# Attention with four heads of one query tile as the unit of work, in place of four query tiles of one head

## The diff under test

The unit becomes one query tile with its four heads beside each other, so 8 units of 1 to 8 key blocks take the place of 4 units of 4 and 4 of 8; every `T` and `PV` is 512 columns wide, and the output product of a tile needs only that tile's unit. Q, the sums, the spread rows, the divided sums and the weights (`pbuf`) are held in rings, placed anew in SBUF, with waits for the ring places; all five orders are written anew. The wait of attention for the last stores of the gates (`g_out`) moves from ScalarE's first `T` to VectorE's first `S`. The projection, the scores' matmul shapes and the output product's matmuls stay.

```diff
-QT = 4
-UNITS = 2 * REP
+UNITS = NST
 HALF = NST // 2
 HEAD_RING = 4
+Q_RING = 6
+SUM_RING = 4
+ROW_RING = 3
+A_RING = 4
 PT_RING = 3
+PBUF_HALF = 32
 HIDDEN = 3.0e38
 
 
 def blocks_of(u):
 
-    return QT * (u // REP + 1)
+    return u + 1
 
 
 def blocks_before(u):
-    return sum(blocks_of(v) for v in range(u))
+    return u * (u + 1) // 2
 
 
 BLOCKS = blocks_before(UNITS)
+
+
+def weight_blocks(n, h):
+
+    it, u = divmod(n, UNITS)
+    here, there = (0, PBUF_HALF) if it % 2 == 0 else (PBUF_HALF, 0)
+    if u < 3:
+        at = here + REP * blocks_before(u) + h * (u + 1)
+    elif u == 4:
+        at = there + 16 + 5 * h if h < 3 else here + 24
+    else:
+        at = (there if u in (3, 6) else here) + h * (u + 1)
+    return range(at, at + u + 1)
+
+
+def last_held(n, h):
+
+    for m in range(n - 1, -1, -1):
+        if any(set(weight_blocks(m, g)) & set(weight_blocks(n, h)) for g in range(REP)):
+            return m
+    return None
 
 
 def order(text):
...
 PE_ORDER = order("""
-T0.0 T0.1 S1.3 PV7.7< qkv6 PV0.0 T0.2 T0.3 S2.0 PV0.1 qkv7 S2.1 PV0.2 PV0.3 T1.0 T1.1 out4< S2.2 S2.3 out5< S3.0
-PV1.0 T1.2 T1.3 S3.1 out6< PV1.1 S3.2 turn4 T2.0 turn5 out7< S3.3 PV1.2 PV1.3 T2.1 T2.2 turn6 qkv0> PV2.0 PV2.1
-S4.0 T2.3 T3.0 turn7 PV2.2 qkv1> S4.1 PV2.3 T3.1 T3.2 S4.2 PV3.0 S4.3 T3.3 PV3.1 S5.0 PV3.2 PV3.3 S5.1 T4.0 T4.1
-S5.2 qkv2> PV4.0 T4.2 T4.3 S5.3 qkv3> PV4.1 PV4.2 T4.4 T4.5 out0 PV4.3 PV4.4 T4.6 T4.7 PV4.5 S6.0 S6.1 PV4.6
-PV4.7 S6.2 turn0> T5.0 T5.1 out1 S6.3 PV5.0 turn1> T5.2 T5.3 PV5.1 out2 PV5.2 T5.4 T5.5 PV5.3 S7.0 PV5.4 T5.6
-T5.7 PV5.5 S7.1 T6.0 PV5.6 S7.2 PV5.7 T6.1 T6.2 turn2> out3 PV6.0 PV6.1 T6.3 T6.4 PV6.2 S7.3 turn3> T6.5 PV6.3
-T6.6 PV6.4 PV6.5 S0.0> S0.1> T6.7 T7.0 PV6.6 S0.2> PV6.7 T7.1 S0.3> T7.2 PV7.0 PV7.1 T7.3 T7.4 PV7.2 S1.0> S1.1>
-T7.5 PV7.3 PV7.4 T7.6 T7.7 PV7.5 S1.2> qkv4> qkv5> PV7.6
+T0.0 S2.1 qkv5 PV7.6< S2.2 PV7.7< S2.3 out6< PV0.0 T1.0 T1.1 turn3 qkv6 S3.0 PV1.0 T2.0 T2.1 S3.1 S3.2 out7<
+S3.3 PV1.1 turn4 T2.2 qkv7 S4.0 PV2.0 T3.0 turn5 S4.1 PV2.1 PV2.2 S4.2 T3.1 T3.2 S4.3 PV3.0 S5.0 PV3.1 T3.3 S5.1
+out0 S5.2 PV3.2 T4.0 T4.1 turn6 PV3.3 out1 S5.3 T4.2 T4.3 S6.0 S6.1 PV4.0 S6.2 PV4.1 T4.4 T5.0 PV4.2 PV4.3 S6.3
+T5.1 T5.2 qkv0> PV4.4 qkv1> out2 PV5.0 T5.3 T5.4 PV5.1 PV5.2 PV5.3 T5.5 T6.0 turn7 qkv2> PV5.4 PV5.5 T6.1 T6.2
+S7.0 qkv3> S7.1 out3 PV6.0 S7.2 PV6.1 T6.3 T6.4 S7.3 PV6.2 PV6.3 T6.5 turn0> T6.6 out4 S0.0> S0.1> PV6.4 S0.2>
+T7.0 turn1> T7.1 PV6.5 PV6.6 S0.3> S1.0> out5 T7.2 T7.3 PV7.0 PV7.1 S1.1> PV7.2 S1.2> T7.4 T7.5 S1.3> PV7.3
+turn2> T7.6 qkv4> PV7.4 S2.0> PV7.5 T7.7
 """)
...
@@ -683,28 +705,29 @@
         minus_one = sb("minus_one", [P, 1])
         eps_col = sb("eps_col2", [P, 1])
         touched = sb("touched2", [P, 1])
-        least = sb("least", [P, 2, QT])
-        lsum = sb("lsum", [P, 2, QT])
-        linv = sb("linv", [P, 2, QT])
+        least = sb("least", [P, SUM_RING, REP])
+        lsum = sb("lsum", [P, SUM_RING, REP])
+        linv = sb("linv", [P, SUM_RING, REP])
         heads = sb("heads", [P, HEAD_RING, QK_COLS])
         rotated = sb("rotated", [P, QK_COLS])
 
+        woT = sb("woT", [P, 2, REP, DIM], F32R)
         v_high = sb("v_high", [P, 2, HALF, D], F32R)
-        pbuf = sb("pbuf", [P, 2, sum(QT + t + 1 for t in range(QT)) * P])
-        q = sb("q", [P, 2, REP, S], F32R)
-        lb = sb("lb", [P, 2, QT * P])
-        pT = sb("pT", [P, PT_RING, 2, QT * P], F32R)
-        aT = sb("aT", [P, 2, REP, QT * P], F32R)
+        q = sb("q", [P, 2, REP, Q_RING, P], F32R)
+        yacc = sb("yacc", [P, NST, DIM])
+        pT = sb("pT", [P, PT_RING, 2, REP * P], F32R)
+        aT = sb("aT", [P, 2, REP, A_RING, P], F32R)
+        lb = sb("lb", [P, ROW_RING, REP * P])
+
+        pbuf = sb("pbuf", [P, 2 * PBUF_HALF, P])
         xt = sb("xt", [P, 2, 2, KC, P], F32R)
         xg = sb("xg", [P, 2, 2, DIM])
-        yacc = sb("yacc", [P, NST, DIM])
-        woT = sb("woT", [P, 2, REP, DIM], F32R)
 
         mask = rotated[:, 0:P]
 
         s_ps = ctx.enter_context(nc.psum_tensor("s_ps", [P, 2, S], F32))
-        t_ps = ctx.enter_context(nc.psum_tensor("t_ps", [P, 2, QT * P], F32))
...
                 if kind == "spread":
                     u, = a
                     n = unit_count(it, u)
-                    if n >= 2:
-                        sp.wait_ge(alo_done, n - 1)
-                    sp.wait_ge(l_out, 16 * (n + 1))
-                    sp.dma_start(lb[:, u % 2, :], l_rows[u].rearrange("(o n) -> o n", o=1).to_broadcast([P, QT * P])).then_inc(lb_in[u % 2], 16)
+                    if n >= ROW_RING:
+                        sp.wait_ge(alo_done, n - ROW_RING + 1)
+                    sp.wait_ge(l_out[n % SUM_RING], 16 * (n // SUM_RING + 1))
+                    sp.dma_start(lb[:, n % ROW_RING, :], l_rows[u].rearrange("(o n) -> o n", o=1).to_broadcast([P, REP * P])).then_inc(lb_in[n % ROW_RING], 16)
                 if kind == "load" and finishes(it):
                     i, = a
                     k = result_count(it, i)
...
                 if kind == "turn":
                     n, = a
-                    act.wait_ge(turned, tile_count(it, n) + 1)
+                    k = tile_count(it, n)
+                    if k >= Q_RING:
+                        act.wait_ge(s_done, s_count(0, k - Q_RING, REP - 1) + 1)
+                    if n >= HALF and it > 0:
+                        act.wait_ge(s_done, s_count(it - 1, UNITS - 1, REP - 1) + 1)
+                    act.wait_ge(turned, k + 1)
                     src = s_ps[:, slot, 0:QK_COLS].rearrange("p (h t) -> p h t", t=P)
-                    act.copy(q[:, 0, :, n * P:(n + 1) * P], src[:, 0:REP, :])
+                    act.copy(q_place(it, n, 0), src[:, 0:REP, :])
                     act.copy(k_place(it, n, 0), src[:, REP, :]).then_inc(qkhi_done, 1)
                 if kind == "S":
-                    u, t = a
+                    u, h = a
                     n = unit_count(it, u)
-                    if t == 0 and n >= 2:
-                        act.wait_ge(linv_done, n - 1)
-                    act.wait_ge(least_done, s_count(it, u, t) + 1)
-                    act.activation(weights(u, t, 0, cols(t, u)), weights(u, t, 0, cols(t, u)), ACT.Exp,
-                                   bias=least[:, u % 2, t:t + 1], scale=-1.0,
-                                   accum_out=lsum[:, u % 2, t:t + 1]).then_inc(exp_done, 1)
+                    if h == 0 and n >= SUM_RING:
+                        act.wait_ge(linv_done, n - SUM_RING + 1)
+                    act.wait_ge(least_done, s_count(it, u, h) + 1)
+                    act.activation(weights(it, u, h), weights(it, u, h), ACT.Exp,
+                                   bias=least[:, n % SUM_RING, h:h + 1], scale=-1.0,
+                                   accum_out=lsum[:, n % SUM_RING, h:h + 1]).then_inc(exp_done, 1)
                 if kind == "a":
                     u, = a
-                    if u == 0 and it > 0:
-                        act.wait_ge(out_done, it * NST)
-                    if u == REP:
-                        act.wait_ge(out_done, it * NST + QT)
-                    act.wait_ge(raw_a_done, unit_count(it, u) + 1)
-                    act.copy(by_tile(aT[:, 0, u % REP, :]), sums_row(u)).then_inc(ahi_done, 1)
+                    n = unit_count(it, u)
+                    if n >= A_RING:
+                        act.wait_ge(out_done, n - A_RING + 1)
+                    act.wait_ge(raw_a_done, n + 1)
+                    act.copy(aT[:, 0, :, u % A_RING, :], sums_row(it, u)).then_inc(ahi_done, 1)
 
         def dve_program(dve):
             dve.wait_ge(consts_ready, 1)
...
                 if kind == "S":
-                    u, t = a
+                    u, h = a
                     n = unit_count(it, u)
-                    if t == 0 and n >= 2:
-                        dve.wait_ge(pt_turned, last_block(it, u - 2) + 1 if u >= 2 else last_block(it - 1, UNITS + u - 2) + 1)
-                    dve.wait_ge(s_done, s_count(it, u, t) + 1)
-                    dve.tensor_tensor_reduce(weights(u, t, 0, cols(t, u)), s_ps[:, slot, 0:cols(t, u)],
-                                             hide[:, NST * P - cols(t, u):], 1.0, HIDDEN, ALU.add, ALU.min,
-                                             accum_out=least[:, u % 2, t:t + 1]).then_inc(least_done, 1)
+                    if n == 0 and h == 0:
+                        for t in range(TPG):
+                            dve.wait_ge(ffn.g_out[t], 16 * (TG + 1))
+                    if h == 0 and n >= SUM_RING:
+                        dve.wait_ge(exp_done, s_count(0, n - SUM_RING, REP - 1) + 1)
+                    held = last_held(n, h)
+                    if held is not None:
+                        dve.wait_ge(pt_turned, last_block(0, held) + 1)
+                    dve.wait_ge(s_done, s_count(it, u, h) + 1)
+                    dve.tensor_tensor_reduce(weights(it, u, h), s_ps[:, slot, 0:cols(u)], hide[:, NST * P - cols(u):],
```

(117 more changed lines are left out.)

15 lines of the change are left out of this document (7 added, 8 removed).

## What the kernel has to compute

```python
x = L0_attn_x
xn = _layernorm(x, axis=-1)
# attention: q, k, v = split(xn @ w_qkv.T)
q = _layernorm(q, qn_g, qn_b); k = _layernorm(k, kn_g, kn_b)
q = q * cos + _rotate_half(q) * sin
k = k * cos + _rotate_half(k) * sin
k = jnp.repeat(k, 4, axis=1); v = jnp.repeat(v, 4, axis=1)
scores = einsum('bhqd,bhkd->bhqk', q, k) / sqrt(128)
scores = where(causal, -inf, scores)
attn = einsum('bhqk,bhkd->bhqd', softmax(scores), v)
s = einsum('bsd,od->bso', attn.transpose(0, 2, 1, 3).reshape(b, s, 2048), w_o)
# feed-forward: quantised weights, (wq - 128) * scale
g = silu(down(silu(gate(xn)) * up(xn)))
x = x + s * g
```

## Where the time went without the edit

| | before |
|---|---|
| median of 3 runs | 1386.73 us (1386.39 to 1388.9) |
| the profiled execution | 1386.28 us, span 1384.5 us |
| TensorE matmul (PE) busy | 1319.7 us, 95% |
| TensorE weight load (PEld) busy | 1130.6 us, 82% |
| VectorE (DVE) busy | 1018.0 us, 74% |
| ScalarE (ACT) busy | 781.2 us, 56% |
| GpSimd (POOL) busy | 567.9 us, 41% |
| PE share of the chain that ended last | 80% (DVE 13%) |
| granted TensorE clock, mean | 0.986 of full speed |

### One profiled run, no edit

One profiled execution on the slowest core, in us unless ns is written; L12 is line 12 of the kernel. 1 busy time (PEld: TensorE's weight loads), 2 busy tenths in 40 slices (PEclk: granted clock), 3 DMA queues, 4 the chain that ended last, 5 costly groups with the idle time before them and its releaser, 6 DMA issues.

```text
span 1384.5 us, 21206 instructions
## 1 busy us (share of the span) xinstructions
PE 1319.7 (95%) x7270; PEld 1130.6 (82%) x7270; DVE 1018.0 (74%) x2571; ACT 781.2 (56%) x1764; POOL 567.9 (41%) x601
## 2 busy tenths in 40 slices
PE   5999999995899999999999999999999999999996
PEld 4777888874788888888888888788888888888884
DVE  6845453136878688878978897988788868987874
ACT  5734343233665656666666655575666565666751
POOL 1222222234743365244526442644265245525411
PEclk9999999997999999999999999999999999999999
DMA  7558775410530252136116433650263126211233
GB/s 233 171 191 296 277 261 199 104 42 0 153 114 9 84 157 93 27 99 184 32 32 167 121 94 94 173 165 12 61 161 107 28 66 186 66 31 47 92 101 97
DMA packets 117453, 160.15 MB, mean 116 GB/s; under 512 B 18528, under 2 KB 68192, under 8 KB 116832
## 3 DMA queue, kind: packets, MB, share of 16 engines
q1 hardware_dynamic: 117344, 158.77, 37.9%
HBM read 120.86 MB, written 37.88 MB: 115 GB/s over the span
## 4 chain that ended last, share of the span: by engine, by line
PE 80%; DVE 13%; issue 2%; DMA 2%; ACT 1%; POOL 1%; SPq 0%; POOLq 0%; DVEq 0%; ACTq 0%
PE s_ps L1161 14%; PE a_ps L1185 13%; PE s_ps L1141 11%; PE gu L520 11%; PE y_ps L1200 11%; PE t_ps L1174 8%; PE s_ps L1142 6%; PE y L535 5%; PE s_ps L1149 2%; DVE pT L1085 2%; DVE pbuf L1078 2%; DVE stats L1032 1%; DVE heads L1051 1%; DVE heads L1058 1%; DVE heads L1064 1%
## 5 line engine op out<-in xcount | busy, mean ns | idle before, releaser
L1002 ACT CAST pT<-t_ps 128x512 fp32r<-128x512 f32 (+3 forms) x384 | 175.2, 480 | 150.9 <-PE t_ps L1174 148.7
L1141 PE MATMUL s_ps<-wT,xt 128*128 128x512 f32 x672 | 237.8, 395 | 0.2 <-DVE v_low L1025 0.2
L1085 DVE TENSOR_TENSOR pT<-t_ps,pT 128x512 fp32r<-128x512 f32 (+3 forms) x384 | 200.9, 548 | 44.8 <-ACT pT L1002 42.7
L1078 DVE CUSTOM_DVE_ANT_0 pbuf<-s_ps,hide 128x256 f32<-128x256 f32 (+7 forms) x256 | 190.6, 751 | 39.7 <-PE t_ps L1174 20.9
L990 ACT ACTIVATE pbuf<-pbuf,least 128x256 f32<-128x256 f32 (+7 forms) x256 | 199.4, 781 | 9.2 <-DVE least L1078 9.2
L1161 PE MATMUL s_ps<-k_low,q 128*128 128x512 f32 (+3 forms) x768 | 196.4, 370 | 7.0 <-DVE least L1078 3.3
L1200 PE MATMUL y_ps<-woT,aT 128*128 128x512 f32 x768 | 191.9, 399 | 7.1 <-POOL aT L955 3.9
L1185 PE MATMUL a_ps<-pT,v_low 128*128 128x512 f32 (+3 forms) x768 | 188.4, 366 | 1.2 <-DVE lb L1092 1.2
L1142 PE MATMUL s_ps<-wT,xt 128*128 128x256 f32 x672 | 188.4, 280 | 0.0
L949 POOL TENSOR_TENSOR linv<-lsum,minus_one 128x4 f32<-128x4 f32 x64 | 69.0, 1078 | 279.9 <-ACT pbuf L990 279.9
L1200 PEld LDWEIGHTS y_ps<-woT,aT 128*128 128x128 f32 x768 | 141.7, 190 | 37.5 <-DVE yacc L1103 4.6
(11 more groups left out here) (116 smaller groups left out, 2312.7 us busy)
## 6 DMA issues: line engine op xcount, KB each, us to landing
xt<-xT_scratch SPq DMA_DIRECT2D x56, 512.0 KB, 4.3
wT<-wqkvT_scratch SPq DMA_DIRECT2D x48, 512.0 KB, 7.2
lb<-l_scratch SPq DMA_DIRECT2D x64, 256.0 KB, 4.1
woT<-woT_scratch SPq DMA_DIRECT2D x32, 512.0 KB, 6.1
wqkvT_scratch<-stage SPq DMA_DIRECT2D x24, 512.0 KB, 3.4
xT_scratch<-xT SPq DMA_DIRECT2D x4, 2048.0 KB, 7.1
woT_scratch<-stage SPq DMA_DIRECT2D x16, 512.0 KB, 3.0
raw<-in_wqkv SPq DMA_DIRECT2D x24, 256.0 KB, 4.0
```

The costliest lines, as they stand in the source:

```text
L1002: act.copy(pT[:, k % PT_RING, 0, c:], t_ps[:, k % 2, c:]).then_inc(pthi_done, 1)
L1078: dve.tensor_tensor_reduce(weights(u, t, 0, cols(t, u)), s_ps[:, slot, 0:cols(t, u)], hide[:, NST * P - cols(t, u):], 1.0, HIDDEN, ALU.add ...
L1085: dve.tensor_tensor(pT[:, k % PT_RING, 1, c:], t_ps[:, k % 2, c:], pT[:, k % PT_RING, 0, c:], ALU.subtract).then_inc(ptlo_done, 1)
L1141: pe.matmul(s_ps[:, slot, 0:REP * D], lhs, wT[:, wp, c, 0:REP * D], start=first, stop=final)
```

## A guess before measuring

The prediction took TensorE as the bound in the middle of attention. From 1386.7 us it subtracted 9.6, 4 and 5 and added 2 for new waits, giving 1370 us, with a range of 1352 to 1387.

## On the chip

The kernel now needs 2.9% less time.

The changed kernel takes 1346.1 us (median of 4 runs, 1345.47 to 1347.57) against 1387.47 us for the kernel before: 0.9705 of its time, 95% interval 0.9693 to 0.9717, so 41.4 us or 3.0% faster. The forecast was 1370 us with a range of 1352 to 1387.

A forecast was written before the change was run, and what follows sets the result against it.

The forecast's parts named there:

- The bound, and TensorE's saving in the full stretches: Middle of attention: TensorE is the bound, matmuls busy 129.58 of 130 us; its own work shrinks a little through PV.
- the wide PV at 9.6 us: PV matmuls in 512-column blocks: a diagonal costs 1.84 instead of 1.99 us, 0.15 us in each of 64.
- the 96 fewer blocks at 4: 96 fewer turns between transposes and PV, and 96 fewer copies and subtractions of pT: some 4 us gained.
- The prices that the prediction read for single shapes: Three PV matmuls, start to start: 0.29 us at 128 columns, 0.44 at 256, 0.52 at 384, 0.74 at 512.
- The other gain is at the end: After the last PV: only tiles 6 and 7 remain of four output products, earlier ones filling idle TensorE time; 5 us gained.
- New waits, 2 us charged: Short units with a row-sum round trip through DRAM each, and four 1024-column scores through two PSUM places: 2 us lost.
- the way to the slower side: VectorE meets wide scores and short units in bunches; TensorE waits about 4 us in each of 8 iterations: 1402 us.

## Afterwards

### Why the prediction was wrong in size: three separate gains, of which it saw one, undersized one and missed one

**The main cause.** The kernel became 41 us faster (1387.5 to 1346.1 us) because a unit of one query tile needs little before it starts and leaves little behind it, and because its products with V are wide. At the opening, scores start after one tile instead of four: with the first scores alone put back behind four tiles, the kernel took 1358.1 us, 12.0 more. At the end, two output products stand behind the last PV instead of four: with the four put back alone it took 1360.6 us, 14.5 more, though some 4.5 us of that exceed what the kernel before takes there. In the full stretches PV is 512 columns wide throughout: with the narrower shapes alone put back it took 1354.4 us, 8.3 more. With all three back it took 1377.4 us, 31.3 more; without the excess at the end, the three account for some 27 of the 41 us. The other 14 us are taken up below.

**The bound, and TensorE's saving in the full stretches: right.** The prediction took TensorE as the bound in the middle of attention and priced the wide PV at 9.6 us and the 96 fewer blocks at 4, 13.6 in all. The traces give 1.7 us in each of 8 iterations (129.1 to 127.4), which is 13.6. With the narrower shapes alone put back the kernel was 8.3 us slower (1.1 us in each iteration). The rest, some 0.58 us an iteration, has no experiment of its own, but most of it can be seen: in each iteration of the kernel before that is away from the change of batch, TensorE stands idle for 0.42 us, waiting for pT, and with the narrower shapes in the new order it does not. Whether fewer blocks or the new order took that wait away is open. The prices that the prediction read for single shapes were rough, and that they add up so well is in part luck. A block cut into 384 + 128 columns cost 0.81 us against 0.69 uncut, as its prices say; but a block cut into 256 + 256 took 0.72 against 0.70, where its price of 0.44 for 256 columns gives 0.88.

**"The other gain is at the end", 5 us: right in kind, too small.** The prediction took 5 us off for two output products out of four that move from behind the last PV to a place ahead of it, "filling idle TensorE time". The traces show 8.0 us beyond the shorter iteration: 12.8 us less behind the last PV, and 4.8 us more ahead of it than the shorter iteration would have. The run with the four products put back lost 14.5, though its last iteration took 3 us longer than that of the kernel before (130.5 against 127.5). That the products fill idle time held: they cost almost nothing ahead of the last PV, which came 0.6 us earlier without them. The term mis-sized is what they cost behind it, which is more than their matmuls: some 3.0 us each, 0.87 us between each two for a VectorE sum (there is one PSUM buffer of results), a longer wait for the divided sums, 3.98 us against 1.26, since the changed kernel has another tile's product to do meanwhile, and behind that wait a first product of 5.33 us at half the clock.

**The opening: missing from the sum.** This is the step that failed. The rows were taken from the full stretch and from the last PV, and the first iteration got no term, although the waits of the kernel before had 16.5 us of TensorE waiting for rotated heads, nearly all of it (16.2 us) at the opening. That wait was not seen as something that the new unit can fill. In the traces the opening, from the first projection to the first transposed weights of the second iteration, became 14.3 us shorter beyond what a shorter iteration gives, the largest of the parts; and with the first scores alone put back behind four tiles the kernel lost 12.0. The stretch around the opening shows both the waits and the clock. Below are us and then the busy us of PE, PEld, VectorE, ScalarE and GpSimd; the number before the last two is the granted clock. First the kernel before:

```profile
310.00:347.00 37.00, 19.02 (x95) 15.79 (x94) 23.11 (x69) 13.87 (x37) 17.58 (x20) 0.72 0.00 0
347.00:380.00 33.00, 27.57 (x153) 23.57 (x152) 28.29 (x92) 23.06 (x62) 24.12 (x26) 0.90 0.60 160
```

Then the kernel after:

```profile
310.00:333.00 23.00, 14.19 (x64) 12.59 (x65) 14.62 (x49) 9.99 (x29) 14.22 (x16) 0.63 0.06 12
333.00:366.00 33.00, 31.36 (x185) 26.77 (x185) 29.29 (x92) 23.74 (x60) 15.59 (x19) 1.00 0.42 110
```

The first transposed weights come at 347 us before, and at 333 us after. In the 33 us that follow, TensorE was busy 27.57 us at a clock of 0.90 before and 31.36 us at 1.00 after. In the first of the two stretches no engine is full, before or after: it is a chain of single tiles through five engines, and what counts is how soon TensorE gets any of its own work out of it. The first scores start at 316.3 us in the changed kernel and at 331.2 in the kernel before.

**New waits, 2 us charged, and the way to the slower side: not seen.** The prediction charged 2 us for wide scores and the round trip of the row sums, and feared 4 us of waits an iteration. In the iterations between the opening and the end, away from the change of batch, TensorE never waits for the wide scores, the row sums or the rings, only 0.18 us for pT: in the 130 us from 630 to 760 it is busy 129.81 us after and 129.58 before, and VectorE's load falls from 106.57 to 103.65 us. So the four 1024-column scores in a row and the round trip of the row sums through DRAM stay hidden behind TensorE's other work. At the change of batch, where VectorE also finishes the result tiles, the two iterations together were 7.6 us over the undisturbed length before and 4.5 after. That 3 us has no experiment of its own, and the three properties put back together leave it there.

**What stays open.** Some 14 us of the 41 have no experiment: 4.6 in the iterations (0.58 us each, from fewer blocks, fewer copies or the new orders), between 3 and 4 at the change of batch, 4.1 at the opening, and 2.1 of the feed-forward's spread. At the opening the trace shows where they lie. Just behind the first transposed weights the kernel before has two more waits of TensorE, and after each the clock falls (0.58 from 363 to 367 us, 0.75 from 367 to 374):

```profile
362.89 2.54 PE L1161 MATMUL s_ps<-k_low,q 128*128 128x384 f32 x9 [2.23 <-DVE v_high L1025]
...
370.41 1.30 PE L1161 MATMUL s_ps<-k_low,q 128*128 128x384 f32 x3 [2.20 <-DVE least L1078]
```

With the first scores alone put back, TensorE has no wait over 0.83 us from there to the next iteration, so these two belong to the other changes of the order or the rings.

### What to carry to other kernels

In a kernel whose middle is full on one engine, look at the first and the last iteration separately: what the unit of work must have before it starts, and what it leaves to be done when it ends, were worth some 12 and 8 us here, together more than what all eight iterations gained (13.6). A long wait at the opening in the list of waits (16.5 us here) belongs into the sum of any change that lets other work start sooner, even if the change seems to be about something else. And work that can be placed ahead of the end's last dependency may cost almost nothing there: two products of 2.9 us moved the last PV by 0.6.

### What the runs showed of the hardware

- With the first scores put back behind four tiles, the same five transposes of one token tile took 0.74 us in TensorE's timeline after an idle time of 2.36 us, and 1.30 us after idle times of 6.71, 3.86 and 5.32 us. The granted clock was 1.00 (2.4 GHz) over the first five and 0.50 (1.2 GHz) over the others, and back at 0.99 from 341.5 us, after 7.4 us in which TensorE was busy 7.3. With four output products put back at the end, the first of them, after 3.98 us of waiting, took 5.33 us at a granted clock of 0.50 where the next took 2.96 at 1.00. The Trainium skill (TensorE: Matmul & The Clock Gate, "What's actually happening") says that the array's default state is the throttled one and that activity releases it; the trace agrees: the clock fell over waits and came back with work, 1.30 against 0.74 us.
- A wide fp32r matmul of 512 columns in the full stream costs 0.69 / 3 = 0.23 us from start to start, with a weight load before each. The Trainium skill (TensorE: Matmul & The Clock Gate, "Back-to-back issue gap") gives about 131 ns for a sustained stream of load and matmul at 512 columns, and about 216 ns for the isolated formula; this trace's 0.23 us is near the second and does not bear out the first. By the first, as an estimate from that page, the wide matmuls here would have taken some 40% less time.
